# Last layer's cross-attention: where the softmax division stands, and the order of scores, turns and values

## The edit

The exponentials go undivided to the turns. The values' product has its operands swapped, so its result has queries in rows; VectorE divides that 128x128 result (`o`), TensorE turns it, and ScalarE copies it with the bias as before. The tile `PN` of the quotients is gone. TensorE takes the scores of batch `s + 2` in two halves, one after the values of batch `s`, the other after the turn of its output; ScalarE's exponentials stand behind its copy of the output. VectorE updates batch `s - 1` ahead of the sums of batch `s`, and scales the next layer's tokens between the sums and the division of batch 3.

```diff
                 def turn_probs(i, u, g):
-                    s.wait(e, "pn", i, u + 1)
+                    s.wait(e, "p", i, 3 * (u + 1))
 ...
-                        m = turn(turned_group(g)[:, j * P:(j + 1) * P], PN[:, u, (4 * g + j) * P:(4 * g + j + 1) * P])
+                        m = turn(turned_group(g)[:, j * P:(j + 1) * P], S[:, u, (4 * g + j) * P:(4 * g + j + 1) * P])
 ...
-                        m = mm(quarter(6, 0), vblk[:, u, j, :], PT[:, u, j, :], j == 0, j == NPC - 1)
+                        m = mm(quarter(6, 0), PT[:, u, j, :], vblk[:, u, j, :], j == 0, j == NPC - 1)
                     if g == 2:
-                        m.then_inc(s["oT_ps"], 1)
+                        m.then_inc(s["av_ps"], 1)
+
+                def turn_outputs(i, u):
+                    s.wait(e, "o", i, u + 1)
+                    turn(quarter(6, 2), o[:, u, :]).then_inc(s["oT_ps"], 1)
```

TensorE's loop:

```diff
             for s in range(OWN):
                 last = s == OWN - 1
-                if s + 2 < OWN:
-                    for k in range(2):
-                        scores3(*of(s + 2), k)
                 for g in range(3):
                     turn_probs3(*of(s), g)
                 if last:
 ...
                     hT_turn(l3f, 0, 0)
                 for g in range(3):
                     attend3(*of(s), g)
+                if s + 2 < OWN:
+                    scores3(*of(s + 2), 0)
                 if last:
                     router(l3f, 0, 2, logits2(1))
+                turn_outputs3(*of(s))
+                if s + 2 < OWN:
+                    scores3(*of(s + 2), 1)
                 project3(*of(s))
```

ScalarE's loop, VectorE's division and VectorE's loop:

```diff
             for s in range(OWN):
                 turned_out3(*of(s))
-                if s + 2 < OWN:
-                    probabilities3(s + 2)
                 if s == OWN - 1:
                     front(0)
                 outputs3(*of(s))
+                if s + 2 < OWN:
+                    probabilities3(s + 2)
 ...
                 def over_sum(i, u):
                     s.wait(e, "den", i, u + 1)
                     e.reciprocal(rden[:, u, :], den[:, u, :]).then_inc(s["rden"], 1)
-                    s.wait(e, "pt_ps", i, 3 * (u + 1 - 2))
+                    s.wait(e, "av_ps", i, u + 1)
                     s.wait(e, "rden", i, u + 1)
-                    e.tensor_tensor(heads(PN, u), heads(S, u), over(rden[:, u, :], 2, NT), ALU.mult).then_inc(s["pn"], 1)
+                    e.tensor_tensor(o[:, u, :].rearrange("p (h d) -> p h d", h=NH), quarter(6, 0).rearrange("p (h d) -> p h d", h=NH),
+                                    over(rden[:, u, :], 2, HD), ALU.mult).then_inc(s["o"], 1)
 ...
             for s in range(OWN):
-                sums3(*of(s))
-                over_sum3(*of(s))
                 if s:
                     updated3(*of(s - 1))
+                sums3(*of(s))
+                if s == OWN - 1:
+                    layer_norm(l3f, 0, 1)
+                over_sum3(*of(s))
                 if s == 2:
                     l3x.wait(e, "xup", 0, 2)
                     layer_norm(l3f, 0, 0)
                 if s + 2 < OWN:
                     less_max3(*of(s + 2))
-            layer_norm(l3f, 0, 1)
```

More of the change, by code:

```diff
@@ L308, in cross_stage @@
             return book.stage(steps, stats=2, mv=2, veps=1, rstd=1, hn=2, hT_ps=2, hT=2, q_ps=2, qT=2, kM=2, vb=2, s_ps=4,
-                              smax=4, s_sub=2, nmax=2, p=6, den=2, rden=2, pn=2, pt_ps=6, pt_act=6, oT_ps=2, oT=2, y_ps=2, xb=1, xup=2)
+                              smax=4, s_sub=2, nmax=2, p=6, den=2, rden=2, pt_ps=6, pt_act=6, av_ps=2, o=2, oT_ps=2, oT=2, y_ps=2, xb=1, xup=2)
         def context_stage(n):
@@ L366, in build @@
         ctxall = wA[:, 4096:4096 + NB * NT].rearrange("p (b t) -> p b t", t=NT)
-        S, PT, kM, qT, vblk, kall, vc, vst, PN = carve(
-            (2, NPC * P), (2, NPC, P), (2, NH, NT), (2, P), (2, NPC, P), (OWN, NT), (NPC, OWN, HD), (NH, OWN, HD), (2, NPC * P), end=FFN_AT)
+        S, PT, kM, qT, vblk, kall, vc, vst = carve(
+            (2, NPC * P), (2, NPC, P), (2, NH, NT), (2, P), (2, NPC, P), (OWN, NT), (NPC, OWN, HD), (NH, OWN, HD), end=FFN_AT)
         PR, SEL, TIE, RNK, G0, GT, EQ, h1_0, y_0, tri, cur, cnt, need, top, PRT, SELT, thr_b = carve(
@@ L876, in outputs @@
                     s.wait(e, "oT_ps", i, u + 1)
-                    plus(oT[:, u, :], quarter(6, 0), b03[:, col + 2:col + 3], s, "oT")
+                    plus(oT[:, u, :], quarter(6, 2), b03[:, col + 2:col + 3], s, "oT")
                 return tokens, queries, exponential_less, exponential, turned_out, outputs
@@ L1312, in project @@
                     mm(quarter(6, 1), oT[:, u, :], w[:, 3, :]).then_inc(s["y_ps"], 1)
-                return tokens, queries, scores, turn_probs, attend, project
+                return tokens, queries, scores, turn_probs, attend, turn_outputs, project
             def spare_free(kind, n):
@@ L1956, in _ @@
             l2x.wait_end(e, "xup")
-            tokens3, queries3, scores3, turn_probs3, attend3, project3 = cross(l3x, w3x, STEPS)
+            tokens3, queries3, scores3, turn_probs3, attend3, turn_outputs3, project3 = cross(l3x, w3x, STEPS)
             def step(i, after, after2):
@@ L2130, in less_max @@
                             .then_inc(s["smax"], 1)
-                    s.wait(e, "pn", i, u + 1 - 2)
+                    s.wait(e, "pt_ps", i, 3 * (u + 1 - 2))
                     s.wait(e, "smax", i, 2 * u + 1)
@@ L2800, in values @@
                 def values(i, u):
-                    s.wait(e, "oT_ps", i - 1, u + 1)
+                    s.wait(e, "av_ps", i - 1, u + 1)
                     e.tensor_tensor(vblk[:, u].rearrange("p c (h d) -> p c h d", h=NH), over(vc[:, :, bt(i, u), :], 2, NH),
@@ L2977, in _ @@
                 exponential(i)
-            e.memset(PN[:, :, PAIRS:NPC * P], 0.0).then_inc(s_spad, 1)
+            e.memset(S[:, :, PAIRS:NPC * P], 0.0).then_inc(s_spad, 1)
             cross(l3x, 4, STEPS)
```

## The program it belongs to

```python
def _L3_xattn_ref(q, k, v, Wq, bq, Wk, bk, Wv, bv, Wo, bo):
    query, key_, value = ...          # split into 16 heads of 8
    logits = jnp.einsum('bhqd,bhkd->bhqk', query, key_) / jnp.sqrt(8.0)
    weights = jax.nn.softmax(logits, axis=-1)
    attn = jnp.einsum('bhqk,bhkd->bhqd', weights, value)
    concat = attn.transpose(0, 2, 1, 3).reshape(q.shape[0], -1, EMBED_DIM)
    return concat @ Wo + bo

x = x + jnp.tanh(g_xattn[3]) * _L3_xattn_ref(_layernorm(x), ctx_1024, ctx_1024, ...)
x = x + jnp.tanh(g_ffn[3]) * _L3_ffn_ref(_layernorm(x), ...)
```

## The kernel as it stood

| what | value |
|---|---|
| median time | 622.9 us |
| profiled execution: time, span of its slowest core | 625.27 us, 623.5 us |
| spans of the eight cores | 609.8 to 623.5 us |
| mean granted TensorE clock of the eight cores | 0.926 to 0.952 |
| TensorE busy / VectorE / ScalarE (share of the span) | 87% / 62% / 46% |
| first scores of the last attention, end of its last projection | 519.5 us, 559.8 us |
| starts of the projections of batches 0 to 3 | 542.87, 549.91, 554.70, 559.34 us |
| ten turns of one batch | 1.25 us |

### One profiled run, no edit

One profiled execution on the slowest core, in us unless ns is written; L12 is line 12 of the kernel. 1 busy time (PEld: TensorE's weight loads), 2 busy tenths in 40 slices (PEclk: granted clock), 3 DMA queues, 4 the chain that ended last, 5 costly groups with the idle time before them and its releaser, 6 DMA issues.

```text
span 623.5 us, 13029 instructions; the slowest of 8 cores (609.8 to 623.5 us)
## 1 busy us (share of the span) xinstructions
PE 539.8 (87%) x4735; PEld 423.0 (68%) x4735; DVE 384.6 (62%) x1193; ACT 285.7 (46%) x678; POOL 192.4 (31%) x306
## 2 busy tenths in 40 slices
PE   2799989999994767979989887998898997789898
PEld 1477757777773557868478774655566775589897
DVE  6569869898864954438753343865766555773311
ACT  2257757787771333355533241333342213455443
POOL 5446546646421120100570022546010163220000
PEclk9779989999996798899969997999998998799999
DMA  6734443333201173256000054000000000000000
GB/s 144 210 105 115 116 100 98 88 99 89 64 17 38 36 224 92 78 137 188 2 1 1 2 157 114 1 1 1 1 1 5 7 1 1 2 1 0 1 10 9
DMA packets 40553, 36.72 MB, mean 59 GB/s; under 512 B 7805, under 2 KB 33989, under 8 KB 40362
## 3 DMA queue, kind: packets, MB, share of 16 engines
q1 hardware_dynamic: 40058, 35.53, 20.8%
q10 hardware_dynamic: 432, 0.36, 0.2%
HBM read 25.38 MB, written 0.26 MB: 41 GB/s over the span
## 4 chain that ended last, share of the span: by engine, by line
PE 67%; DVE 13%; ACT 7%; DMA 5%; issue 5%; SPq 2%; POOL 1%; DVEq 0%; ACTq 0%; POOLq 0%
PE ps L1247 62%; PE ps L1251 5%; ACT arena L831 3%; DMA arena<-bfly_dn_dram 2%; DMA arena<-bfly_up_dram 1%; DVE x L2485 1%; ACT arena L860 1%; DMA arena<-arena 1%; DVE arena L441 1%; DVE smx L2203 1%; SPq L462 1%; DVE arena L2324 1%; DVE arena L2432 1%; SPq L715 1%; DMA b<-b_dram 1%
## 5 line engine op out<-in xcount | busy, mean ns | idle before, releaser
L1247 PE MATMUL ps<-arena 128*77 128x128 bf16 (+11 forms) x3500 | 386.1, 297 | 27.1 <-DMA arena<-bfly_dn_dram 3.8
L1247 PEld LDWEIGHTS ps<-arena 128*128 128x128 f32 (+7 forms) x3500 | 297.8, 151 | 86.1 <-issue 33.4
L831 ACT ACTIVATE arena<-ps 128x128 f32<-128x128 f32 (+6 forms) x207 | 71.5, 373 | 71.0 <-PE ps L1247 46.9
L909 ACT ACTIVATE arena<-ps 77x512 f32<-77x512 f32 x128 | 75.2, 592 | 36.2 <-PE ps L1247 34.7
L1251 PE MATMUL ps<-eye,arena 128*128 128x128 f32 (+3 forms) x302 | 57.7, 292 | 13.2 <-DVE arena L441 4.6
L1251 PEld LDWEIGHTS ps<-eye,arena 128*128 128x128 f32 (+3 forms) x302 | 35.7, 145 | 35.5 <-issue 23.3
L2203 DVE TENSOR_REDUCE smx<-ps 128x6 f32<-128x462 f32 (+1 forms) x96 | 52.1, 572 | 9.3 <-PE ps L1247 8.5
L1228 ACT ACTIVATE arena<-ps,b 128x256 f32<-128x256 f32 x64 | 26.9, 471 | 25.4 <-PE ps L1247 25.0
L447 POOL TENSOR_TENSOR veps<-mv,eps 128x2 f32<-128x2 f32 (+1 forms) x12 | 2.3, 194 | 111.3 <-DVE mv L435 111.3
L2116 DVE SCALAR_TENSOR_TENSOR x<-ps,comb,x 128x128 f32<-128x128 f32 x32 | 9.7, 346 | 35.6 <-PE ps L1247 35.5
L1247 PE MATMUL ps<-arena,w0x 128*128 128x256 f32 (+2 forms) x44 | 20.5, 560 | 10.6 <-DMA b<-b_dram 6.2
(11 more groups left out here) (282 smaller groups left out, 751.0 us busy)
## 6 DMA issues: line engine op xcount, KB each, us to landing
arena<-arena SPq DMA_DIRECT2D x96, 64.0 KB, 2.0
arena<-arena SPq DMA_DIRECT2D x54, 57.8 KB
arena<-w_dram SPq DMA_DIRECT2D x8, 256.0 KB, 3.2
arena<-w_dram SPq DMA_DIRECT2D x1, 2048.0 KB, 10.1
arena<-bfly_up_dram SPq DMA_DIRECT2D x7, 256.0 KB, 3.1
arena<-bfly_dn_dram SPq DMA_DIRECT2D x7, 256.0 KB, 2.8
x<-x_dram SPq DMA_DIRECT2D x3, 512.0 KB, 5.7
arena<-wkv_dram SPq DMA_DIRECT2D x1, 1024.0 KB, 7.7
```

What stands on the lines that cost most here:

```text
L831: e.activation(out_, in_, ACT.Copy).then_inc(s[name], 1)
L909: e.activation(PT0[0:NT, b % 2, 4 * k:4 * k + 4, :].rearrange("p h q -> p (h q)"), ps[0:NT, st_bank(b, k), :], ACT.Exp, scale=HD ** -0.5). ...
L1247: return e.matmul(o_, lhsT, rhs, start=start, stop=stop)
```

## Expected

TensorE was taken to set the end. Two longer cycles 4.6, unfilled waits 1.6 and next-layer tokens 2, less 2 gained, made about +6 us; one more for the clock gave 630 us, range 623.5 to 637.

## Measured

Change in run time: +1.5%.

The changed kernel takes 1.0148 times as long as the kernel before (95% interval 1.0098 to 1.0199), some 9 us of 623. The median of its five runs is 637.45 us (633.26 to 641.78). Two of the five, the longest, are left out of the ratio, because the cores of one die ran at a lower granted clock in them; the other three lie between 633.26 and 637.45 us. The profiled execution took 634.61 us, its slowest core 632.8 us.

The account below looks back on a forecast made before the run.

Parts of the forecast that it names:

- the division taken off VectorE brings nothing: Attention's loop: dividing 1232 values leaves VectorE, which TensorE did not wait for; no gain counted.
- the first turns start ahead of batch 2's scores: Start of the attention's loop on TensorE: first turns no longer wait behind batch 2's scores; 2 us gained.
- two cycles of maximum, exponentials, copy, values and scores: Attention's loop: each cycle becomes a chain of about 9.3 us instead of 7.0, twice; +4.6 us.
- the unfilled wait for the division in batch 2: Batch 2, likewise batch 3: no scores fill the wait for division, turn and copy; about +0.8 us each.
- the last batch loses 0.8 us for division and turn and about 2 us for the next layer's tokens behind the sums: Batch 3: unfilled division, turn and copy, about +0.8 us; next layer's tokens behind its sums, TensorE waiting, about +2.
- an idle of over 2 us lowers the clock: TensorE's two long cycles: idles over 2 us may lower the granted clock, adding 1 to 4 us; one taken.
- the strongest way not to be slower: Attention's loop: waits of some 0.8 us a batch close, exponentials hide, kernel ends at 621 us; no separate chance given.
- The rival: Experiments' alternative: division and extra turn on TensorE's path are the main cause, keeping the ratio above 1.01; no chance given.

## Looking back

### Why the prediction was right, and where its sizes were off

The main cause of the slower time, 1.0148 times the time before, is the order of ScalarE's queue. The change put the scores of batch s+2 behind the values of batch s, so the exponentials of batch s+2 become possible late, and in ScalarE's queue they still stand ahead of the copies of batch s+1 that TensorE waits for. With only these copies moved ahead of the exponentials, and the new division kept, the kernel took 1.0001 times the time before (0.9963 to 1.004) instead of 1.0148, and the attention's loop, from the start of the last query product to the start of the next layer's first product on TensorE, fell from 34.62 to 27.75 us, where the kernel before has 26.42.

The trace of the changed kernel shows that ScalarE does not step past its waiting exponentials. The turns of batch 1 ran from 542.97 to 544.23; ScalarE stood idle to 543.86, waiting for a maximum of batch 2, then made its exponentials, and began the copies at 546.13, 3.16 us after the start of the turns. With the copies first in its queue they began 0.63 us after it (540.01 and 540.64 in that run). The Trainium skill's page "TensorE: Matmul & The Clock Gate" calls the queues of ScalarE, VectorE and GpSimd strict FIFO in its opening table; this trace agrees for ScalarE, as the copies began 1.9 us after the last turn had ended.

The loop's parts, each from one start on TensorE to the next, on the slowest core of each profile (us):

| kernel | last queries to projection 0 | to 1 | to 2 | to 3 | to next layer | sum |
|---|---|---|---|---|---|---|
| before | 9.63 | 7.04 | 4.79 | 4.64 | 0.32 | 26.42 |
| after | 8.37 | 10.09 | 9.30 | 6.53 | 0.33 | 34.62 |
| after, idle time filled with turns | 8.30 | 8.68 | 7.82 | 6.52 | 0.33 | 31.65 |
| after, copies ahead of exponentials | 8.38 | 6.69 | 5.83 | 6.52 | 0.33 | 27.75 |
| division moved, scores and exponentials in their old order | 10.01 | 7.42 | 5.35 | 6.52 | 0.33 | 29.63 |

Point by point:

- Said: the division taken off VectorE brings nothing, since TensorE did not wait for it. It held. In the loop of the kernel before TensorE had no wait for VectorE; after the change VectorE is busy 4 us less and the loop is 8.2 us longer.
- Said: the first turns start ahead of batch 2's scores, about 2 us gained. Measured: 9.63 to 8.37, so 1.26 us. The gain is real but smaller. TensorE does the same scores, turns and values there in either order, and partly at the low clock in either order (before, the eight score products took 4.31 us; after, the turns took 2.34 us and the values with the first scores 4.66 us). A wait of 0.79 us for ScalarE's copy of the output, ahead of projection 0, is gone; the rest of the gain was not traced.
- Said: two cycles of maximum, exponentials, copy, values and scores cost 4.6 us more, and the unfilled wait for the division in batch 2 another 0.8. With the low clock taken out by the useless turns, the two passages cost 8.68 + 7.82 - 7.04 - 4.79 = 4.67 us more. The chain is the one that was measured: exponentials, then copies, then values. The total, 5.4 us, held nearly, but by luck, as the split did not. The prediction gave both cycles the same scores and compared both with 7.0 us. The second has no scores behind its values, and took 7.82 us with its wait for the division in it, where 9.3 and 0.8 had been said; before it had taken only 4.79, so it still holds the larger part of the loss.
- Said: the last batch loses 0.8 us for division and turn and about 2 us for the next layer's tokens behind the sums. Measured: 6.53 against 4.64, 1.89 us in all, 1.04 of it the wait for those tokens. That wait was overrated, because the turns of batch 3 run during part of the sums.
- Said: an idle of over 2 us lowers the clock, 1 to 4 us, taken as one more. This is the term with the largest error. The clock was at half behind both waits, and keeping it up with useless turns brought 34.62 - 31.65 = 2.97 us. The same page of the Trainium skill says in "Loop structure matters more than you think" that the loop nest determines whether the matmuls stay warm. These traces agree as far as the order of one engine's calls in the loop goes: the same products saw a clock of 0.50 to 0.68 in stretches of 2 us with ScalarE's exponentials ahead of its copies, and 1.00 with the copies ahead.
- Said as the strongest way not to be slower: the waits of some 0.8 us close, the exponentials hide, and the kernel ends at 621 us. They did not hide while the copies stood behind them. With the copies ahead of them they did, and that kernel took 1.0001 times the time before (0.9963 to 1.004).

The forecast was 630 us, 1.011 of the time before, against 1.0148 measured (1.0098 to 1.0199). That it came so near is in part luck, as its errors partly cancel: 0.7 us too much gained at the start, 0.9 too much lost in the last batch, 0.7 too much in the two cycles, and 2 us too little for the clock.

The rival, that the division on TensorE's path is what costs, explains a smaller part. With the division moved and the scores in their old order the loop takes 29.63 us, 3.2 more than before, and in these 3.2 us lies the wait of 1.0 us for the next layer's tokens, which comes from VectorE's sums standing ahead of their scaling. The new place of the scores wins 1.9 us back once ScalarE's queue fits (27.75). So the scores do fill TensorE's waits, as the change meant them to; what was left out was to reorder the engine that feeds it. The 1.33 us that remain are a balance: 1.88 us lost in the last batch and 1.04 in the passage to projection 2, where no scores are left to fill the waits, against 1.60 gained in the first two passages. Whether the sums of batch 3 behind the scaling would bring part of it back was not tested.

### What to carry to other kernels

When work is moved later on one engine, look at what stands behind its consumer in the other engines' queues: here exponentials that had become late blocked copies that were ready. Moving one call in ScalarE's queue was worth 6.9 us of the loop, where the 4 us of VectorE's work that the change saved were worth nothing. And a long wait on TensorE is to be priced with the slow products behind it: the two waits of 2.70 us cost another 3 us by the clock, while behind idles of 0.96 and 1.04 us in these runs it stayed at 1.00.

### What was not expected of the hardware

The size of the clock's part was not expected. The prediction had taken 1 us for it. It cost 2.97 us, three quarters of the excess of the waits themselves, which were 2 x (2.70 - 0.72) = 3.96 us longer than with the copies ahead. Useless turns in idle time, 1.91 us each time, made the loop shorter though they added work.
